# Setup of a graph kernel reordered: weights parked unscaled, eight early neighbour sums, column sums off the matrix engine, and 64 products of ones ahead of the first weights

**Trace summary.** One profiled execution on the slowest core, in us unless ns is written; L12 is line 12 of the kernel. 1 busy time (PEld: TensorE's weight loads), 2 busy tenths in 40 slices (PEclk: granted clock), 3 DMA queues, 4 the chain that ended last, 5 costly groups with the idle time before them and its releaser, 6 DMA issues.

```text
span 1147.3 us, 13741 instructions
## 1 busy us (share of the span) xinstructions
PE 1095.7 (96%) x5766; PEld 549.6 (48%) x5766; DVE 646.0 (56%) x982; ACT 351.3 (31%) x516; POOL 68.0 (6%) x73
## 2 busy tenths in 40 slices
PE   4799779989999999999999999999999999999997
PEld 3664334445544444554444545444454544444466
DVE  6643877997725723761561475265157526515777
ACT  2951222013323222332322333222233222222354
POOL 0110000200000002000000200000020000003100
PEclk9799999999999999999999999999999999999998
DMA  8650000000000000000000000000000000003002
GB/s 320 210 232 1 1 0 1 1 0 1 1 1 1 1 1 1 1 1 1 1 1 1 1 1 1 1 1 1 1 1 1 1 1 1 1 1 115 1 1 75
DMA packets 11005, 28.02 MB, mean 24 GB/s; under 512 B 2368, under 2 KB 6080, under 8 KB 8896
## 3 DMA queue, kind: packets, MB, share of 16 engines
q1 hardware_dynamic: 10944, 27.14, 6.4%
HBM read 25.04 MB, written 2.10 MB: 24 GB/s over the span
## 4 chain that ended last, share of the span: by engine, by line
PE 79%; DVE 16%; ACT 3%; DMA 1%; issue 1%; SPq 0%; DVEq 0%; ACTq 0%
PE psum L1326 34%; PE psum L1344 33%; PE psum L1263 4%; PE psum L1424 2%; DVE psum L942 2%; DVE psum L941 1%; PE psum L1206 1%; DVE Xu L879 1%; ACT psum L527 1%; PE psum L1596 1%; DVE Xv L879 1%; DVE Xu L884 1%; DVE Xu L890 1%; DVE Xv L890 1%; DVE Xv L884 1%; DVE Xu L887 1%
## 5 line engine op out<-in xcount | busy, mean ns | idle before, releaser
L1344 PE MATMUL psum<-work,W 128*128 128x512 f16 x2160 | 477.4, 382 | 14.1 <-DVE work L931 5.0
L1344 PEld LDWEIGHTS psum<-work,W 128*128 128x128 f16 x2160 | 212.6, 99 | 269.6 <-issue 15.1
L1326 PE MATMUL psum<-Xv,Lp 128*128 128x512 fp8e4 x896 | 197.3, 379 | 0.0
L1326 PE MATMUL psum<-Xu,Lp 128*128 128x512 fp8e4 x896 | 196.0, 379 | 0.0
L1326 PEld LDWEIGHTS psum<-Xu,Lp 128*128 128x128 f16 x896 | 87.7, 98 | 104.8
L527 ACT ACTIVATE psum<-psum,gate_b,inv 128x512 f32<-128x512 f32 x80 | 60.0, 751 | 254.1 <-DVE psum L942 254.1
L1326 PEld LDWEIGHTS psum<-Xv,Lp 128*128 128x128 f16 x896 | 87.8, 98 | 103.0
L941 DVE SCALAR_TENSOR_TENSOR psum<-work,c_gate,psum 128x512 f32<-128x512 f16 x120 | 89.8, 748 | 22.8 <-PE psum L1344 22.8
L942 DVE SCALAR_TENSOR_TENSOR psum<-work,c_gate,psum 128x512 f32<-128x512 f16 x120 | 90.7, 756 | 4.2
L914 DVE TENSOR_TENSOR work<-psum,work 128x512 f32<-128x512 f32 x16 | 11.1, 692 | 138.7 <-PE psum L1326 138.7
L924 DVE SCALAR_TENSOR_TENSOR work<-work,u_scale 128x512 f16<-128x512 f32 x48 | 36.1, 751 | 87.3 <-ACT work L504 87.3
(11 more groups left out here) (165 smaller groups left out, 841.0 us busy)
## 6 DMA issues: line engine op xcount, KB each, us to landing
work<-adj_dram SPq DMA_DIRECT2D x16, 1024.0 KB, 8.0
Xv<-x_dram SPq DMA_DIRECT2D x8, 256.0 KB, 7.8
Xv<-x_dram SPq DMA_DIRECT2D x4, 512.0 KB, 8.1
out_dram<-Xv SPq DMA_DIRECT2D x8, 256.0 KB, 2.0
Xu<-L_gnn_r_W_dram SPq DMA_DIRECT2D x1, 768.0 KB, 7.0
Xu<-L_gnn_z_W_dram SPq DMA_DIRECT2D x1, 768.0 KB, 8.4
Xu<-L_gnn_h_W_dram SPq DMA_DIRECT2D x1, 768.0 KB, 9.9
Xv<-L_gnn_o_W_dram SPq DMA_DIRECT2D x2, 256.0 KB, 3.4
```

The source lines that it names most:

```text
L1326: last = mm(bank[SET_BANKS[d][b]], Lp[:, part, piece, i, :], moving(d, p, right, i), start=(fresh and i == 0 and part == HI), stop=(i == H ...
L1344: last = mm(b, W16[:, wp, q, k, m * P:(m + 1) * P], src, start=(first and i == 0 and j == 0), stop=(final and i == len(kts) - 1 and j == 2))
```

**Starting point.**

| | us |
|---|---|
| median of 3 runs | 1150.14 (1149.54 to 1150.39) |
| the profiled execution's own time | 1149.19 |
| span of its profile | 1147.3 |
| TensorE matmuls busy | 1095.7 (96%) |
| VectorE busy | 646.0 (56%) |
| ScalarE busy | 351.3 (31%) |
| GpSimd busy | 68.0 (6%) |

**Task.**

```python
h = maximum(layernorm(x), 0)
state = h
for _ in range(5):
    s_in = state @ in_W.T + in_b
    s_out = state @ out_W.T + out_b
    a_in = A @ s_in
    a_out = A.T @ s_out
    a = concatenate([a_in, a_out, state], axis=-1)
    r = sigmoid(a @ r_W.T + r_b)
    z = sigmoid(a @ z_W.T + z_b)
    joined = concatenate([a_in, a_out, r * state], axis=-1)
    h_hat = tanh(joined @ h_W.T + h_b)
    state = (1 - z) * state + z * h_hat
```

**Patch.**

- Folded weights go to scratch unscaled (`park_combined`) and are scaled and split later; the fold of the third gate no longer waits for the split of the first.
- The 16 first sums are taken in another order. The first eight are copied unscaled to scratch by ScalarE (`park_sum`) and split later; they begin once four adjacency tiles are turned, and the other twelve turns and the turns of the state stand at fixed places among them.
- The column sums leave TensorE: VectorE adds the two halves of each of 16 columns of tiles (`fold_columns`), and ScalarE sums what results (`sum_column`). GpSimd takes the diagonals of the column sums and a quarter of the first normalisation, VectorE another quarter.
- The adjacency differences are made in another order and at other places: 16 of the 64 parts before the first gates, 28 in the rest of the first step, and 20 in the second step, where 9 stand behind its first two chunks.
- 64 products of a 128 x 128 tile of ones stand first on TensorE.

The core of the diff:

```diff
...
-GROUPS0 = [(p, d, q, f) for p in range(2) for d in range(2) for q in ((0, 1) if p + d == 0 else (1, 0))
+GROUPS0 = [(p, d, q, f) for d in range(2) for p in range(2) for q in ((0, 1) if d == 0 else (1, 0))
            for f in range(FT)]
-GROUP0_BANKS = [0, 1, 2, 4, 7, 0, 1, 2, 0, 1, 2, 3, 0, 1, 2, 3]
+GROUP0_BANKS = [0, 1, 0, 1, 0, 1, 0, 1, 2, 3, 0, 1, 0, 1, 2, 3]
+EARLY = 8
+WARM = 64
+SPLITS0 = [0, 1, 2, 3, 8, 9, 10, 11, 6, 7, 4, 5, 12, 13, 14, 15]
+TURN_ADJ_AT = {(0, 8): 4, (0, 22): 5, (1, 4): 6, (1, 14): 7, (1, 26): 8, (2, 8): 9, (2, 22): 10,
+               (3, 2): 11, (3, 14): 12, (3, 26): 13, (4, 8): 14, (4, 20): 15}
+TURN_X_AT = {(1, 20): 0, (2, 14): 1, (2, 28): 2, (3, 8): 3, (3, 20): 4, (4, 2): 5, (4, 14): 6, (4, 28): 7}
...
+        wc = [[Lp[:, (2 * q + h) // 3, S2 + (2 * q + h) % 3, :, :].rearrange("p t n -> p (t n)").bitcast(F32)
+               for h in range(2)] for q in range(3)]
+        sums = [Xu[:, p, T2:T2 + 2, :].rearrange("p k n -> p (k n)").bitcast(F32).rearrange(
+            "p (s n) -> p s n", s=4) for p in range(2)]
+        folded = work[:, 0:8192].rearrange("p (s n) -> p s n", s=TILES)
...
+        def early_sum(g):
+            p, d, q, f = GROUPS0[g]
+            return sums[p][:, 2 * q + f, :]
+        def column_tile(n, p):
+            return Xu8[:, p, n // HALF:n // HALF + 3:2, (n % HALF) // 2, :, n % 2]
...
+            def diag_column(n):
+                pool.wait_ge(cols_summed, COLUMNS.index(n) + 1)
+                nc.gpsimd.tensor_scalar(deg[:, 1, tile_cols(0, n // 2, n % 2)], ident16[:, :],
+                                        dcol2[:, n:n + 1], None, ALU.mult).then_inc(diag_out, 1)
+            def first_norm(c):
+                pool.wait_ge(norms_ready, 1)
+                for j in range(4 * c, 4 * c + 4):
+                    ins = nc.gpsimd.tensor_scalar(xs[:, j, :], xs[:, j, :], mv[:, j, 0:1], rstd[:, j:j + 1],
+                                                  ALU.subtract, ALU.mult)
+                ins.then_inc(pool_chain, 1)
+                pool.wait_ge(pool_chain, 1)
+                nc.gpsimd.tensor_scalar(xs[:, 4 * c:4 * c + 4, :], xs[:, 4 * c:4 * c + 4, :], 0.0, None,
+                                        ALU.max).then_inc(h0_pool, 1)
...
+            def park_combined(q):
+                act.wait_ge(w_combined, q + 1)
+                for h in range(2):
+                    ins = nc.scalar.activation(wc[q][h], bank[COMBINED_BANKS[q] + h], ACT.Copy)
+                ins.then_inc(wc_parked, 1)
             def combined(q):
-                b = COMBINED_BANKS[q]
-                act.wait_ge(w_combined, q + 1)
                 act.wait_ge(sigma_ready, 1)
-                nc.scalar.activation(W16[:, HI, q, 0:4, :].rearrange("p k n -> p (k n)"),
-                                     psum[:, b:b + 2, :].rearrange("p b n -> p (b n)"), ACT.Copy,
-                                     scale=sigma[:, q:q + 1]).then_inc(wc_hi, 1)
+                act.wait_ge(wc_parked, q + 1)
+                for h in range(2):
+                    ins = nc.scalar.activation(W16[:, HI, q, 2 * h:2 * h + 2, :].rearrange("p k n -> p (k n)"),
+                                               wc[q][h], ACT.Copy, scale=sigma[:, q:q + 1])
+                ins.then_inc(wc_hi, 1)
...
+            def sum_column(n):
+                act.wait_ge(cols_folded, COLUMNS.index(n) + 1)
+                nc.scalar.activation(folded[:, n, :].bitcast(F8), folded[:, n, :].bitcast(F8), ACT.Copy,
+                                     accum_out=dcol2[:, n:n + 1], saturate=False).then_inc(cols_summed, 1)
+            def park_sum(g):
+                act.wait_ge(sum0_done, g + 1)
+                act.wait_ge(own_w_turned, 3)
+                nc.scalar.activation(early_sum(g), bank[GROUP0_BANKS[g]], ACT.Copy).then_inc(sum0_parked, 1)
+            def split_uv0(i):
+                g = SPLITS0[i]
                 p, d, q, f = GROUPS0[g]
-                act.wait_ge(sum0_done, g + 1)
+                if g < EARLY:
+                    act.wait_ge(sum0_parked, g + 1)
+                    src = early_sum(g)
+                else:
+                    act.wait_ge(sum0_done, g + 1)
+                    src = bank[GROUP0_BANKS[g]]
                 if p == 1:
                     act.wait_ge(gate_summed, G * (1 if q == 1 else 2))
-                nc.scalar.activation(uv[:, 4 * q + 2 * d + f, HI, :], bank[GROUP0_BANKS[g]], ACT.Copy,
+                nc.scalar.activation(uv[:, 4 * q + 2 * d + f, HI, :], src, ACT.Copy,
                                      scale=u_scale[:, 0:1]).then_inc(uv0_hi, 1)
...
             take_turned(2)
+            park_combined(1)
+            cast(0)
             first_norm(1)
-            first_norm(2)
-            first_norm(3)
-            combined(0)
-            combined(1)
-            cast(0)
             first_left(0)
-            first_left(1)
+            park_combined(2)
             cast(1)
             first_left(2)
+            cast(2)
+            cast(3)
+            first_left(1)
             first_left(3)
-            cast(2)
+            cast(4)
+            cast(5)
+            own_weights(0)
+            cast(6)
+            own_weights(1)
+            cast(7)
+            own_weights(2)
+            cast(8)
+            park_sum(0)
+            cast(9)
+            combined(0)
+            cast(10)
+            park_sum(1)
+            cast(11)
+            combined(1)
+            cast(12)
+            cast(13)
+            park_sum(2)
+            cast(14)
             combined(2)
-            cast(3)
-            for q in range(3):
-                own_weights(q)
-            for i in range(4, TILES):
-                cast(i)
+            cast(15)
+            park_sum(3)
+            for i, n in enumerate(COLUMNS):
+                if i in (2, 8, 14):
+                    park_sum(4 + (2, 8, 14).index(i))
+                sum_column(n)
+            park_sum(7)
             act.wait_ge(u_scale_ready, 1)
-            for g in range(4):
-                split_uv0(g)
-            for i in range(2 * CHUNKS):
+            for i in range(5):
+                split_uv0(i)
+            for i in range(4):
                 deg_taken(i)
+            split_uv0(5)
+            deg_taken(4)
+            deg_taken(5)
             act.wait_ge(scales_ready, 1)
             act.wait_ge(biases_loaded, 16 * 4)
             split_state(0)
-            for g in range(4, 8):
-                split_uv0(g)
+            deg_taken(6)
+            deg_taken(7)
+            split_uv0(6)
+            split_uv0(7)
             chunk(0)
             chunk(1)
...
+            def fold_columns(n):
+                nc.vector.tensor_tensor(folded[:, n, :].bitcast(F8).rearrange("p (q n) -> p q n", q=2),
+                                        column_tile(n, 0), column_tile(n, 1), ALU.add,
+                                        saturate=False).then_inc(cols_folded, 1)
...
-            first_low(1)
             take_adj(0)
             first_low(2)
+            take_adj(1)
+            take_adj(2)
+            take_adj(3)
+            first_low(1)
             first_low(3)
-            take_adj(1)
-            low_combined(2)
             dve.wait_ge(c_summed, 1)
             dve.wait_ge(sigma_ready, 1)
             for q in range(3):
                 ins = nc.vector.tensor_scalar(c_gate[:, 2 * q:2 * q + 2, :].rearrange("p u s -> p (u s)"),
-                                              bank[0][:, 4 * q:4 * q + 4], sigma[:, q:q + 1], None, ALU.mult)
+                                              bank[1][:, 4 * q:4 * q + 4], sigma[:, q:q + 1], None, ALU.mult)
             ins.then_inc(c_ready, 1)
-            for q in range(3):
...
+            dve.wait_ge(adj_cast, TILES)
+            dve.wait_ge(adj_t_ready, TILES)
+            for n in COLUMNS:
+                fold_columns(n)
+            link(nc.vector.tensor_reduce(dtop[:, :], deg_col[:, :], AX.X, ALU.max))
+            dve.wait_ge(cols_summed, TILES)
+            link(nc.vector.tensor_reduce(tmp[:, 0:1], dcol2[:, :], AX.X, ALU.max))
             link(nc.vector.tensor_tensor(dtop[:, :], dtop[:, :], tmp[:, 0:1], ALU.max))
             nc.vector.tensor_scalar(top_diag16, ident16[:, :], dtop[:, 0:1], None, ALU.mult).then_inc(deg_top_ready, 1)
...
+            def largest_degree():
+                dve.wait_ge(deg_top_spread, 1)
+                link(nc.vector.tensor_reduce(dtop[:, :], bank[7][:, 0:P], AX.X, ALU.max))
+                link(nc.vector.tensor_scalar(dtop[:, :], dtop[:, :], 1.0, None, ALU.max))
+                power_of_two(k_scale[:, 0:1], dtop[:, 0:1], 10)
+                nc.vector.tensor_scalar(u_scale[:, 0:1], k_scale[:, 0:1], 1.0 / STATE_SCALE, None,
+                                        ALU.mult).then_inc(u_scale_ready, 1)
+            PIECES = (T3, T2, T4, T1)
+            BUILD = [(d, p, k, i) for d, p, kinds in
+                     ((1, 0, (T3, T2, T4)), (0, 0, PIECES), (1, 0, (T1,)), (1, 1, (T3, T2, T4)),
```

(246 more changed lines are left out.)

51 lines of the change are left out of this document (18 added, 33 removed).

**Forecast.** TensorE was taken to bound the kernel from about 54 us, and before that a chain through weights and normalisation. Terms 12 + 7 + 14 - 6 = 27 us gave a forecast of 1123 us, between 1111 and 1136.

**After the run.** The edit saved 1.0% of the run time.

The median went from 1150.27 to 1138.23 us, a ratio of 0.9895 (95% interval 0.9879 to 0.9911). The kernel became 12 us faster; 27 us had been forecast, and the time lies above the range. The profiled execution took 1137.12 us, with a span of 1135.3 us.

What follows compares the result with a forecast made beforehand.

Steps and rivals of the forecast that it cites:

- earlier start: Kernel start: with the weights parked, the first neighbour sum begins at 42 us instead of 54.51, saving 12 us.
- column sums: Column sums on TensorE: up to 7.7 us there goes, saving 7 us; the replacement's some 20 us runs beside early sums.
- waits around the first gates: TensorE ahead of and between the first gates: 10 us of waits go, plus 4 us from smaller gaps and low clock.
- The wait in the third chunk: Third chunk on TensorE: the 4.13 us wait mostly stays, as 20 differences stand among the splits before it.
- The second step: Second step: nine differences stand behind its first two chunks; the fifth releases the next quarter's second product, costing about 6 us.
- The rival: VectorE becomes the limit: 20 us folds, 24 us late differences and 6 us wait give some 1167 us; slower given 0.05.
- The products of ones: Wait for the first weights on TensorE: the products fall into it and are worth a microsecond either way.

**Why the prediction was wrong.**

The prediction summed 12 us for an earlier start, 7 us for the column sums, 14 us for waits around the first gates, and took off 6 us for differences moved into the second step: 27 us. The kernel gained 12. The direction was right, and so was the gain as a whole (33 us said, 30.9 measured up to the third chunk's gates); the two steps on what comes back were not. The third chunk's wait was to stay at its size and grew, and the second step cost twice the 6 us.

**The main cause of the outcome.** The gain is the earlier start, 9.9 us, and 2.9 us that were left over in the stretch of the first sums. The waits that vanished in front of the first gates were not a gain: the 64 differences of adjacency pieces that VectorE makes cost about the same before the change and after it, measured by turning them all into short fills in either kernel (1126.43 us for the one before, 1117.46 us for the one after). Cut into stretches, that took 24.1 us off the kernel before and 20.8 us off the kernel after, where 3.6 us of the second step stayed even so, with a wait of 2.73 us for the fills among them. The change moved differences behind the first gates, and their price moved along: 5.8 us more in the third and fourth chunk, 12.6 us more in the second step.

**The earlier start (12 us said, 9.9 measured).** That the first sum would no longer stand behind the split of the weights was right. It was put at 42 us, by normalisation, casts and stores; it came at 44.44. The chain there runs through a load of biases that landed at 29.11 us, and through their 48 matmuls, which took 8.82 us where the kernel before took 5.48 us for them: TensorE had idled 3.40 us, and the granted clock stood at 0.50 from 35 to 40 us, its level of 1.2 GHz. The sum left this load out; before the change the bias sums began at 40.51 us without a wait. ScalarE ended the fourth cast at 39.97 us, and a turn (0.75 us) and a store (1.22 us) behind it make 41.9 us, an estimate from this trace: the load and the slow matmuls behind it are what is left. The size of this term is not firm: in the profiles of the kernel after and of its five variants the first sum begins between 43.51 and 46.62 us, in two of the kernel before and its variant at 54.35 and 56.54. Which share of the 9.9 us is due to parking the weights and which to the new order of the first 40 us was not separated by a run. Some of it is work that only changed sides: 24 turns stood in front of the first sum and now stand behind it.

**The column sums and the waits around the first gates (7 + 14 us said, 20.95 measured).** That their sum came out is luck: what was left of the one fell short, and the other was larger than said. With the differences made into fills on both sides, the stretch from the first sum to the third chunk differs by 2.9 us, and not by 7; the other 18.1 us, and not 14, are waits and low clock that the differences had caused there. The column sums themselves were sized about right. All 256 matmuls of them stood in TensorE's way for 6.4 us, 32 at a time for 0.80 us, as here before the change:

```profile
87.81 0.94 PE L1250 MATMUL psum<-ones,Xv 128*128 128x2 f16 x32
88.61 0.61 PE L1239 MATMUL psum<-ident,Xv 128*128 128x128 f16 x8
```

What the prediction put at nothing is what filled their place: the 24 turns (2.4 us), and the first eight products at low clock, 3.48 us where eight at 0.216 us take 1.7.

**The wait in the third chunk (said: it mostly stays; measured: 5.8 us more in the third and fourth chunk).** This is the first step that failed. The 4.13 us there were taken to stay at about their size, because differences stand among the splits before and after. But 16 of them now stand among the last four sums, 27.6 us of matmuls, with eight splits and four more differences to do in the same time. Here is VectorE beside these sums (the first two lines, and later ones):

```profile
196.70 0.74 DVE L1027 SCALAR_TENSOR_TENSOR work<-Xu,u_scale,work 128x512 f16<-128x512 f32 x1
197.35 2.29 DVE L1016 TENSOR_TENSOR Xu<-Xu 128x1024 fp8e4<-128x1024 fp8e4 x1
...
213.25 4.61 DVE L1005 TENSOR_TENSOR Xv<-Xv 128x1024 fp8e4<-128x1024 fp8e4 x4
217.79 0.73 DVE L1027 SCALAR_TENSOR_TENSOR work<-psum,u_scale,work 128x512 f16<-128x512 f32 x1
218.45 4.61 DVE L1010 TENSOR_TENSOR Xv<-Xv 128x1024 fp8e4<-128x1024 fp8e4 x4
222.99 0.73 DVE L1027 SCALAR_TENSOR_TENSOR work<-psum,u_scale,work 128x512 f16<-128x512 f32 x1
223.65 4.61 DVE L1013 TENSOR_TENSOR Xv<-Xv 128x1024 fp8e4<-128x1024 fp8e4 x4
228.19 0.73 DVE L1027 SCALAR_TENSOR_TENSOR work<-psum,u_scale,work 128x512 f16<-128x512 f32 x1
```

VectorE came to this work at 196.70 us, 9.4 us after TensorE had begun the sums, and it took 32.2 us where the sums take 27.6. Before the change it came 8.3 us late to eight sums, and its 55.0 us of work went beside 55.2 us of matmuls, so the lag did not grow. TensorE was through with its sums at 214.9 us; VectorE was in the first of three blocks of four differences, with three splits between and behind them, and worked on without a gap to 228.9 us, 14 us later; TensorE waited 2.22 and 5.95 us for the splits. The 12 matmuls between these two waits took 4.45 us; at the 0.216 us of one in the undisturbed stretch they would take 2.6. With 20 differences as fills (these 16 and the four in the chunks behind them) both waits went, and the kernel took 1123.58 us. About 4 us of the lag fall beside work of GpSimd: while it ran four additions and subtractions (196.86 to 204.64 us), two differences took 2.29 and 2.28 us instead of 1.21, and two splits 1.75 instead of 0.74. That the two engines held each other up was not tested by a run, and it is no difference between the kernels: before the change, too, differences beside this work took about 2 us.

**The second step (6 us said, 12.6 measured).** The mechanism was right: nine differences stand behind the second chunk's gates, and the fifth of them released the second product, after a wait of 7.02 us.

```profile
383.33 1.21 DVE L1016 TENSOR_TENSOR Xu<-Xu 128x1024 fp8e4<-128x1024 fp8e4 x1
384.46 4.62 DVE L1005 TENSOR_TENSOR Xu<-Xu 128x1024 fp8e4<-128x1024 fp8e4 x4
```

The five end at 389.1 us, and the product starts at 389.14. With the last 20 differences as fills the wait fell to 2.72 us and the time to 1132.97 us. Of the 6.6 us that the term fell short, the wait itself was 1.0 longer than said. The rest, but for 0.8 us, is what the term left out: the clock behind a wait, and a wait that was not seen. The 96 matmuls behind the gap took 22.65 us, 1.8 us more than the 20.89 us that the same work took at a granted clock of 1.00 once all 64 differences were fills; the windows of the kernel after show it (stretch, its length, busy time of TensorE, its weight loads, VectorE, ScalarE and GpSimd, then the granted clock):

```profile
382.00:389.00 7.00, 0.12 (x1) 0.00 (x0) 6.96 (x7) 0.60 (x1) 0.00 (x0) 0.78 0.00 0
389.00:394.00 5.00, 4.86 (x15) 1.91 (x16) 4.63 (x5) 0.00 (x0) 0.00 (x0) 0.63 0.01 3
```

And at the second step's start TensorE waited 3.03 us for combinations of the state that VectorE made late; this wait vanished with the 20 differences around the third chunk, so it is their lag, carried on.

**The rival (VectorE becomes the limit, 1167 us).** Its mechanism was at work, by 18.4 us instead of the 50 that it was given (20 for folds, 24 for late differences, 6 for the wait). The folds of the columns were no part of it: TensorE had no gap from 60.6 to 216 us, while they ran from 90.81 to 109.04 us.

**The products of ones (a microsecond either way).** Right: without them the kernel took 1137.59 us, a ratio to the kernel before of 0.9894 where the change has 0.9895. With them the first eight turns of the weights took 1.09 us, without them before the change 1.94. The granted clock reads 1.00 there in either trace, so the rows do not show that it was the clock. But the first sum waits for the biases, and during their sums the granted clock was 0.59 and then 0.50, with the products of ones in front.

**The sum.** 2.1 us of the start, 5.8 of the third chunk, 6.6 of the second step and 0.5 in the rest make 15.0 us, which is the distance from 1123 to 1138.2.

**What to carry to other kernels.**

When a wait vanishes because work was moved off its engine's queue, follow that work to its new place before counting the gain: lay the engine's busy time in the new stretch beside the time that stretch has, and add what the engine is still behind with when it begins. A run in which the moved work is made nearly free, in the kernel before and in the one after, says at once whether its price fell or only moved. To a wait of several microseconds on TensorE add the low clock that can follow it: here 1.8 us behind a wait of 7.02 us.

**What the runs showed of the hardware that was not expected.**

GpSimd stood still while VectorE folded. One 128 x 128 float16 diagonal took 16.263 us, from 93.30 us until the folds were over (they ended at 109.04), where the shortest took 0.637 us; the 16 of the rows, made earlier with less on VectorE, took 0.656 us on average. The instructions of the column diagonals in the kernel after (count, then shortest, median and longest in ns):

```profile
L406 POOL TENSOR_SCALAR work<-ident,dcol x16: 637/828/16263, 93.3 to 123.2; 128x128 f16<-128x128 f16 x16
```

The Trainium skill's page "SBUF — State Buffer", section "Who interferes with whom", states that a VectorE instruction with two SBUF inputs contends with a GpSimd instruction that reads SBUF. The trace agrees: the folds have two inputs there, and one instruction of GpSimd sat out nearly all of them. It cost nothing here, since TensorE reached the matmuls that read the diagonals without a wait.

GpSimd's quarter of the normalisation took 1.696 us for each 128 x 256 tile, where VectorE took 0.480 us, and ScalarE was kept waiting 3.79 us by it; by the chain the first sum did not wait for it.
